# Attention scores: low products of both heads together, on 64 rows each, and a stacked tile of two parts

**Trace summary.** How to read it: one execution, slowest core, us unless ns; L and a number is a source line. 1 busy time by engine, 2 the same in 40 slices (tenths; PEclk the granted TensorE clock), 3 DMA queues, 4 the chain that set the end, 5 groups by cost and what they waited for, 6 DMA issues and landing times.

```text
span 2148.0 us, 57683 instructions
## 1 busy us (share of the span) xinstructions
PE 2034.0 (95%) x16164; PEld 1957.7 (91%) x16164; DVE 1853.7 (86%) x6148; ACT 1662.3 (77%) x4763; POOL 1525.7 (71%) x2552
## 2 busy tenths in 40 slices
PE   6999999999999999999999999999979999999994
PEld 6999999999999999999999999999968998999994
DVE  6999999989899998989899999989986577767766
ACT  6989898888888888888888888888865555555552
POOL 4565678787878888887878888787755666555536
PEclk9999999999999999999999999999999999999997
DMA  7777777877777877766566666565667788788875
GB/s 202 192 180 187 195 208 201 208 210 208 201 204 211 215 207 208 191 166 167 155 162 171 170 166 163 154 167 151 170 203 253 271 279 284 269 268 279 267 239 192
DMA packets 252736, 439.99 MB, mean 205 GB/s; under 512 B 35600, under 2 KB 145680, under 8 KB 252432
## 3 DMA queue, kind: packets, MB, share of 16 engines
q1 hardware_dynamic: 227856, 369.17, 60.8%
q0 software_dynamic: 24576, 67.14, 10.0%
HBM read 133.40 MB, written 135.00 MB: 125 GB/s over the span
## 4 chain that ended last, share of the span: by engine, by line
PE 52%; DVE 18%; POOL 17%; issue 7%; ACT 2%; DMA 2%; another core or an unknown queue 1%; SPq 0%; POOLq 0%; DVEq 0%; ACTq 0%
PE pj L115 6%; POOL E L878 5%; PE pj L117 5%; PE pj L116 5%; PE pT L990 5%; PE pV L1003 4%; DVE E L1231 4%; PE epG L115 4%; PE epG L117 4%; PE epG L116 4%; PE epT L1743 3%; DVE PT_lo L1250 3%; POOL sorted_rows L857 3%; PE pS L979 2%; PE pS L980 2%
## 5 line engine op out<-in xcount | busy, mean ns | idle before, releaser
L878 POOL TENSOR_SCALAR E<-E,rinv 128x256 f32<-128x256 f32 x1024 | 478.7, 477 | 275.7 <-DVE rinv L1206 262.4
L1071 ACT ACTIVATE E<-E,negmax 128x256 f32<-128x256 f32 x1024 | 508.7, 502 | 1.6 <-DVE negmax L1231 1.6
L1231 DVE CUSTOM_DVE_ANT_0 E<-pS,m_in 128x256 f32<-128x256 f32 x1024 | 386.5, 414 | 19.5 <-PE pS L980 18.2
L1706 POOL DMA_INDIRECT block<-expert_rows,slot x256 | 247.8, 968 | 199.7 <-remote 65.5
L1250 DVE TENSOR_TENSOR PT_lo<-pT,PT_hi 128x512 fp32r<-128x512 f32 x512 | 350.1, 684 | 21.4 <-ACT PT_hi L1089 17.5
L1089 ACT ACTIVATE PT_hi<-pT 128x512 fp32r<-128x512 f32 x512 | 304.8, 595 | 12.9 <-PE pT L990 5.2
L990 PE MATMUL pT<-ident,E 128*128 128x128 f32 x2048 | 308.6, 273 | 4.6 <-POOL E L878 2.8
L1003 PE MATMUL pV<-PT_hi,V 128*128 128x256 f32 x1024 | 285.5, 301 | 7.1 <-DVE PT_lo L1250 7.1
L979 PE MATMUL pS<-qk_st 128*128 128x256 f32 x1024 | 270.6, 286 | 10.5 <-DMA qk_st<-qk_sp 10.3
L980 PE MATMUL pS<-qk_st,qk_sp 128*128 128x256 f32 x1024 | 267.2, 282 | 0.0
L1003 PE MATMUL pV<-PT_lo,V 128*128 128x256 f32 x1024 | 266.0, 282 | 0.0
(11 more groups left out here) (318 smaller groups left out, 6811.8 us busy)
## 6 DMA issues: line engine op xcount, KB each, us to landing
qk_st<-qk_sp SPq DMA_DIRECT2D x512, 192.0 KB
qk_st<-qk_sp SPq DMA_DIRECT2D x512, 128.0 KB
sorted_rows<-qk_st SPq DMA_DIRECT2D x144, 256.0 KB
xg<-sorted_rows SPq DMA_DIRECT2D x72, 512.0 KB
expert_rows<-block SPq DMA_DIRECT2D x72, 512.0 KB
x_in<-in_x SPq DMA_DIRECT2D x32, 256.0 KB
c_in<-in_ctxT SPq DMA_DIRECT2D x32, 256.0 KB
m_in<-in_mask SPq DMA_DIRECT2D x32, 256.0 KB
```

What stands on the lines that cost most here:

```text
L878: last = pool.tensor_scalar(e[:, t, :], e[:, t, :], rinv[:, r, t:t + 1], 1.0, ALU.mult, ALU.mult)
L1071: last = act.activation(E[r][:, t, :], E[r][:, t, :], ACT.Exp, bias=negmax[:, r, t:t + 1], scale=-1.0, accum_out=rowsum[:, r, t:t + 1])
L1231: last = dve.tensor_tensor_reduce(out=E[r][:, t, :], in0=pS[g % 2][:, t, :], in1=m_in.tile(b)[:, t, :], scale=-1.0, scalar=BIG, op0=ALU.ad ...
L1706: pool.indirect_dma_start(out=cbuf[n % NCB][:, j, :], out_offset=None, in_=expert_rows[g][0:units_filled(s) * S, :], in_offset=bass.Indire ...
```

**Old kernel.**

| | before |
|---|---|
| median time of 3 runs | 2147.51 us (2147.51 to 2148.06) |
| profiled execution | 2149.79 us, its span 2148.0 us |
| granted TensorE clock, mean | 0.987 |
| TensorE busy (matmul) | 2034.0 us, 95% |
| VectorE busy | 1853.7 us, 86% |
| ScalarE busy | 1662.3 us, 77% |
| GpSimd busy | 1525.7 us, 71% |
| L979 and L980, score matmuls | 1024 each, mean 286 and 282 ns |
| L1231, VectorE reads the scores | 1024, mean 414 ns |

**Reference program.**

```python
# layer: x (32, 256, 256); 16 heads of 64; S = 256 queries and 256 keys
x = x + xattn(layernorm(x), ctx, ctx, mask, Wq, Wk, Wv, Wo, 16)
x = x + ffn(layernorm(x), ...)      # 16 experts, top 4, and a shared one
# inside xattn, for each batch and head:
scores = einsum('bhqd,bhkd->bhqk', qh, kh) + attn_mask
probs = softmax(scores)
ctx = einsum('bhqk,bhkd->bhqd', probs, vh)
```

**Change tried.** The low K part is no longer copied, and `qk_st` holds two parts (high K with high K, high Q with low Q). The zeros for the clearing of other rows get a tile of their own. The products of high Q and low K are taken from `qk_sp` directly, with the 64 partitions of the head alone, into the bank of that head; the four of a pair are issued one behind the other, head 0 and head 1 in turn, ahead of the stacked products of head 0. They begin to fill both banks, so they wait until VectorE has read both heads of the pair before. The stacked products are added to them.

```diff
--- before.py
+++ after.py
@@ -542,9 +542,10 @@
         K_HI, Q_HI, K_LO, Q_LO = range(4)
         qk_sp = [sb(f"qk_sp{i}", [P, 4, S], F32R) for i in range(QK_RING)]
-        qk_st = [sb(f"qk_st{i}", [P, 2, 3, S], F32R) for i in range(2)]
+        qk_st = [sb(f"qk_st{i}", [P, 2, 2, S], F32R) for i in range(2)]
+        zeros = sb("zeros", [DH, D])
         s_qkst = [[sem(f"s_qkst{i}_{a}") for a in range(2)] for i in range(2)]
-        s_qkz = sem("s_qkz")
+        s_zeros = sem("s_zeros")
         E = [sb(f"E{i}", [P, NT, S]) for i in range(E_RING)]
         PT = [pair_of(f"PT{i}", [P, NT, S]) for i in range(PT_RING)]
@@ -704,13 +705,11 @@
             def stack(pair):
                 src, to = qk_sp[qk_buf(pair)], qk_st[pair % 2]
                 sp.wait_ge(s_pjfree, number[("q", pair)] + 1)
-                if pair == 0:
-                    sp.wait_ge(s_qkz, 4)
                 for a in range(2):
                     if pair >= 2:
                         sp.wait_ge(s_S, 2 * (pair - 2) + a + 1)
-                    sp.dma_start(f32(to[half(a), a, :, :]), f32(src[half(a), K_HI:Q_LO, :])).then_inc(s_qkst[pair % 2][a], DMA)
-                    sp.dma_start(f32(to[half(1 - a), a, 0:2, :]), f32(src[half(a), K_HI:Q_LO + 1:Q_LO, :])).then_inc(
+                    sp.dma_start(f32(to[half(a), a, :, :]), f32(src[half(a), K_HI:K_LO, :])).then_inc(s_qkst[pair % 2][a], DMA)
+                    sp.dma_start(f32(to[half(1 - a), a, :, :]), f32(src[half(a), K_HI:Q_LO + 1:Q_LO, :])).then_inc(
                         s_qkst[pair % 2][a], DMA)
             def store(b):
@@ -720,12 +719,11 @@
             def clear_sorted(s, n):
                 if s == n == 0:
-                    sp.wait_ge(s_qkz, 4)
+                    sp.wait_ge(s_zeros, 1)
                 if s >= 2 and n == units_filled(s) - shared.clears_of(s):
                     shared.cleared_here(sp, s - 2)
                 to = shared.sorted_rows[group_of(s)].rearrange("(c p r) d -> c p r d", p=DH, r=CLEAR_ROWS // DH)
-                zeros = f32(qk_st[0][half(1), 0, K_LO, :])
-                sp.dma_start(to[n], zeros.unsqueeze(1).broadcast_to([DH, CLEAR_ROWS // DH, D])).then_inc(shared.s_zero[s % 2], DMA)
+                sp.dma_start(to[n], zeros[:, :].unsqueeze(1).broadcast_to([DH, CLEAR_ROWS // DH, D])).then_inc(shared.s_zero[s % 2], DMA)
             def store_normed(b):
                 sp.wait_ge(s_xn2, NT * (b + 1))
@@ -799,10 +797,8 @@
         def _(pool):
             pool.memset(mhalf[:, :], -0.5).then_inc(s_const, 1)
             pool.wait_ge(s_const, 1)
-            for i in range(2):
-                for a in range(2):
-                    pool.memset(f32(qk_st[i][half(1 - a), a, K_LO, :]), 0.0).then_inc(s_qkz, 1)
-            pool.wait_ge(s_qkz, 4)
+            pool.memset(zeros[:, :], 0.0).then_inc(s_zeros, 1)
+            pool.wait_ge(s_zeros, 1)
             pool.memset(shared.ones[:, :], 1.0).then_inc(s_ones, 1)
             pool.wait_ge(s_ones, 1)
             pool.iota(rowcol[:, :], [[1, P]], base=0, channel_multiplier=-1,
@@ -968,16 +964,25 @@
                                               [w[:, k, :] for w in wo], k == first, k == end - 1)
                 last.then_inc(s_pj, 1)
+            def low_scores(pair):
+                plain = qk_sp[qk_buf(pair)]
+                pe.wait_ge(s_pjfree, number[("q", pair)] + 1)
+                if pair:
+                    pe.wait_ge(s_max, 2 * pair)
+                for t in range(NT):
+                    for a in range(2):
+                        pe.matmul(pS[a][:, t, :], plain[half(a), Q_HI, t * P:(t + 1) * P], plain[half(a), K_LO, :],
+                                  start=t == 0, stop=False)
+
             def scores(g):
                 pair, a = divmod(g, 2)
-                plain, stacked = qk_sp[qk_buf(pair)], qk_st[pair % 2]
+                if a == 0:
+                    low_scores(pair)
+                stacked = qk_st[pair % 2]
                 stacked_here(pe, pair, a)
-                if g >= 2:
-                    pe.wait_ge(s_max, g - 1)
                 for t in range(NT):
-                    at = slice(t * P, (t + 1) * P)
-                    pe.matmul(pS[g % 2][:, t, :], stacked[:, a, Q_HI, at], stacked[:, a, K_HI, :], start=True, stop=False)
-                    last = pe.matmul(pS[g % 2][:, t, :], plain[:, Q_HI, at], stacked[:, a, K_LO, :], start=False, stop=True)
+                    last = pe.matmul(pS[a][:, t, :], stacked[:, a, Q_HI, t * P:(t + 1) * P], stacked[:, a, K_HI, :],
+                                     start=False, stop=t == NT - 1)
                 last.then_inc(s_S, 1)
             def transpose_probs(g):
```

**Predicted.** TensorE was taken to bound the attention stage. Overlap saving 61 us against shape changes costing 82 to 179 us gave +21 to +118 us; the lower end was taken, for 2168 us, range 2098 to 2235.

**Effect.** New time over old: 1.0108, so slower.

The kernel after takes 2171.71 us (median of 6 runs, 2169.15 to 2174.55) against 2148.3 us for the kernel before beside it: 23.4 us slower, ratio 1.0108, 95% interval 1.0095 to 1.0121. The profiled execution took 2172.29 us, its span is 2170.5 us, and the granted clock is 0.989 (0.987 before). One execution of the kernel before, beside the later experiments, took 2748.56 us at a granted clock of 0.668; it is left out of every median and ratio here.

A forecast was written before the change was run, and what follows sets the result against it.

The forecast's parts named there:

- TensorE bounds the attention phase: Attention stage: TensorE is the bound, busy 486.49 of 500 us from 1000 to 1500 us, with VectorE next at 463.93.
- The low products overlap two at a time: Four low products of a pair, on half rows and own banks, run two at a time: 0.24 us less a pair, 61 us.
- Two changes of shape cost 0.32 to 0.70 us a pair: Array shape changes twice in each of 256 pairs, costing 82 to 179 us; lower end taken, with the weight load hidden.
- A loss would not be cushioned: Attention stage: VectorE's limited room would shrink a gain below 61 us, but a slower TensorE would show its loss uncushioned.
- The wait for VectorE's pass over both heads would only eat from a gain: Even head's scores wait for VectorE's pass over the odd head before; 0.54 us of room, some eaten by a faster TensorE.
- The copies are off the path: Smaller copies leave less to the DMA queues, but no wait for them costs much, so nothing is gained there.
- The range, up to 2235 us: Whole kernel: time forecast between 2098 and 2235 us, with chances of 0.36 faster, 0.10 within 0.2% and 0.54 slower.
- The sum: Whole kernel: changes of shape (82 to 179 us) against the overlap's gain (61 us) give +21 to +118 us.

**Why the prediction came out near the time, and where its reasons failed.**

The cause of the 23.4 us is double, and both parts were measured alone. One is a lengthened wait: the even head's scores wait until VectorE has read the scores of both heads of the pair before. Put into the kernel before with nothing else changed, it costs 0.65% (0.47 to 0.83%; medians 2169.15 against 2155.96 us; about 14 us). The other is the two changes of the array's shape between 128 and 64 rows in each pair, with the side-by-side low products already set against them. A kernel with the changes of shape but without the wait, and without the odd head's two low products, costs 0.41% (0.28 to 0.54%; 2166.3 against 2156.62 us; about 9 us). Together they are 1.06%, the change is 1.08% (0.95 to 1.21%).

- **TensorE bounds the attention phase: right, but not alone.** It is busy 98% of 200 to 1500 us in both kernels, and all of the loss lies there (last pass over scores at 1584.1 us against 1562.0). VectorE, 93% busy, ended the wait that makes up about half of the loss.
- **The low products overlap two at a time, worth 0.24 us a pair or 61 us: right.** Four low products on both halves and two stacked ones took 0.99 us from the last values product before them to the projection behind them; two low products on one half and two stacked ones took 0.98 us.
- **Two changes of shape cost 0.32 to 0.70 us a pair, and the lower end was taken, with the weight load hidden: mis-sized.** They cost 0.39 us a pair (0.99 us less five turns, a turn being the 0.12 us between the starts of two ordinary products), 100 us in all, not 82. At each border the start came 0.09 us late, less than the 0.16 us of an array run fully empty; but the weight load was partly bare: the first matmul behind the border lasted 0.39 us in place of 0.28, and the next start came 0.22 us behind it. By the Trainium skill, TensorEngine Tiling (Array Packing), Tiling Modes, a change of mode drains the engine. The trace agrees that a border costs time, with 0.21 us between starts where 0.12 is the rule; whether the array ran fully empty it can't show, as the ends of matmuls are modelled and the record of the last product before the border still runs for 0.07 us. The same section says that tiles run independently, and the two starts at the same 0.01 us agree with that.
- **A loss would not be cushioned: this step failed.** Net of the overlap the changes of shape add 0.99 - 0.84 = 0.15 us a pair, 38 us in all, and only 9 reached the time. TensorE had 30.1 us of idle time in 1300 us before, most of it waiting for VectorE and GpSimd, and the longer scores ran into it; with the changes of shape but without the lengthened wait 12.2 us were left. With the low products issued head by head, so with four changes of shape a pair and no overlap, 195 us were added and 130 arrived (2285.89 against 2156.17 us), with no idle time left at all.
- **The wait for VectorE's pass over both heads would only eat from a gain: this step failed too.** It was given no price in a loss. The room of 0.54 us was read at one pair. In the same trace the room has a median of 0.64 us but is negative at 43 of 255 pairs, by 18.1 us in all. When the wait was added alone, 18.9 us of it came up at 42 places, up to 0.5 us each, and about 14 us showed in the time.
- **The copies are off the path: right.** TensorE waited for them for 2.8 us in 1300 before. A third of one copy was taken away, the DMA share fell from 0.70 to 0.60, and the kernel got no faster; the smaller copies were not measured alone.
- **The range, up to 2235 us: narrower than its own terms.** The sum reached +118 us, which is 2266 us. Nothing was said of why the last 31 us were left out.

That the forecast of 2168 us was near 2171.71 is luck. It counted 21 us for the changes of shape less the overlap. They were 18 us larger than taken, some 29 us of them were hidden, and a wait worth some 14 us had no price; these three errors nearly cancel.

**What to carry to other kernels.**

Products on half of the rows pay only in long runs. Here in and out of the shape cost 0.39 us, which is more than three turns of 0.12 us. If later turns of such a run cost no more than 0.12 us each, which no run here tested, it must take at least four full-width turns off before it wins; this one took two off. Where several products fill several banks in one run, count the wait it makes: every bank must be free before the run starts, and with the reader of those banks 93% busy that one lengthened wait cost 0.65% by itself. Read its price over all places of the trace and not at one: sum up where the products start before the reader has finished. And price an added length and an added wait by runs that hold one each, for an engine that is 98% busy hid three quarters of 38 us of added length, but only about a quarter of 18.9 us of added wait.

**What the runs showed of the hardware that was not expected.**

- The order in the program did not set how many low products ran together: with head 0's two ahead of head 1's two, all four still went in two turns (0.99 us for the stretch, as with heads in turn), although two on one half start 0.22 us apart when they are alone. Which head each record belongs to is not recorded.
- Each border between 64-row and 128-row products shows twice: a start 0.21 us behind the last one in place of 0.12, and a first matmul 0.39 us long in place of 0.28, with the next start 0.22 us behind it, in both directions.
- Busy time of TensorE hides delays: a matmul lasts 0.28 us and gives way after 0.12 us, so a start late by up to 0.16 us leaves no idle time. Before, projection products of 256 columns started 126.7 ns apart in the mean and 118 ns in the median; with TensorE busy all the time the mean was 120.3 ns.
- In the changed kernel, scores issued behind the projection in every other step raised the loss against the kernel before from 1.08% to 2.93%, through VectorE (66.0 us of waits for scores in place of 3.8) and back to TensorE.
